# Softmax scale moved to ScalarE, and one maximum instruction for two head groups, in a fused attention, state-space and expert block

### Which function is being tuned?

```python
def _L0_xattn_ref(x, xf, ...):
    xn, xfn = _layernorm(x, ln_g, ln_b), _layernorm(xf, tln_g, tln_b)
    q = (xn @ q_w + q_b).reshape(B, T, H, dh)      # 16 heads of 32
    k = (xfn @ k_w + k_b).reshape(B, N, H, dh)     # N = 257
    v = (xfn @ v_w + v_b).reshape(B, N, H, dh)
    att = einsum('bthd,bnhd->btnh', q, k) / sqrt(dh)
    w = softmax(att, axis=2)
    return einsum('btnh,bnhd->bthd', w, v).reshape(B, T, D)

x = x + xattn(layernorm(x), ctx)
x = x + state_space_scan(layernorm(x))     # exp, softplus, a scan over 1024 positions
x = x + expert_mlp(layernorm(x))           # 8 experts, 2 chosen for each token, and a shared one
```

### Which lines change?

The two score banks become one tensor of two banks, and one reduction takes the negated maxima of two head groups from it: it waits for the later of the two scores. The four multiplications by the inverted sums go from VectorE to ScalarE, as activations with a scale per row, placed ahead of the copies of the values; ScalarE waits there for the inverted sums. VectorE keeps the reciprocal.

```diff
-        T0, T1, K0, K1, S0, S1, Y0, R0 = [bank(n) for n in ("T0", "T1", "K0", "K1", "S0", "S1", "Y0", "R0")]
+        T0, T1, K0, K1 = [bank(n) for n in ("T0", "T1", "K0", "K1")]
+        S01 = ctx.enter_context(nc.psum_tensor("S", [P, 2, 512], F32))
+        Y0, R0 = [bank(n) for n in ("Y0", "R0")]
+        S0, S1 = S01[:, 0, :], S01[:, 1, :]
@@ vector
             def maxima(b, p, blocks):
-                for m in blocks:
-                    dve.wait_ge(s_done, b * DB + m + 1)
-                    dve.tensor_reduce(neg_max[:, p, m:m + 1], SC[m % 2][:, 0:N], AX_X, ALU.max,
-                                      negate=True).then_inc(max_ready, 1)
-
-            def softmax_scale(b, p):
+                m = blocks[1]
+                dve.wait_ge(s_done, b * DB + m + 1)
+                dve.tensor_reduce(neg_max[:, p, m - 1:m + 1], S01[:, :, 0:N], AX_X, ALU.max, negate=True).then_inc(max_ready, 2)
+
+            def softmax_inverse(b, p):
                 dve.wait_ge(exp_done, (b + 1) * DB)
                 dve.reciprocal(prob_inv[:, p, :], prob_sum[:, p, :]).then_inc(inv_ready, 1)
-                dve.wait_ge(inv_ready, b + 1)
-                for m in range(DB):
-                    dve.tensor_scalar(prob[:, p, m, :], prob[:, p, m, :], prob_inv[:, p, m:m + 1], None,
-                                      ALU.mult).then_inc(prob_ready, 1)
@@ vector, step
                 if attend:
-                    softmax_scale(b, p)
+                    softmax_inverse(b, p)
@@ scalar, step
                 if now:
                     decay_exp(*now, range(0 if r == 3 else 8, NS))
                 if attend:
+                    act.wait_ge(inv_ready, b + 1)
+                    for m in range(DB):
+                        act.activation(prob[:, p, m, :], prob[:, p, m, :], ACT.Identity, scale=prob_inv[:, p, m:m + 1]).then_inc(prob_ready, 1)
                     for n in range(NT):
                         value_out(b, p, n)
```

### What does the profiler show before the change?

One profiled execution on the slowest core, in us unless ns is written; L12 is line 12 of the kernel. 1 busy time (PEld: TensorE's weight loads), 2 busy tenths in 40 slices (PEclk: granted clock), 3 DMA queues, 4 the chain that ended last, 5 costly groups with the idle time before them and its releaser, 6 DMA issues.

```text
span 1419.8 us, 19966 instructions
## 1 busy us (share of the span) xinstructions
PE 1246.9 (88%) x6502; PEld 954.6 (67%) x6503; DVE 932.6 (66%) x1403; ACT 716.4 (50%) x1726; POOL 92.8 (7%) x143
## 2 busy tenths in 40 slices
PE   3899999989898998989757589889999999999980
PEld 1477776767676776767533234388999889898970
DVE  7233349899898989998899830334555655557663
ACT  1255567676675767667645300134445444455550
POOL 5000000000000000000000040000000000000004
PEclk9999999999999999999868799999999999999995
DMA  6010020201102020200040042224556645566736
GB/s 220 3 52 27 16 96 17 87 25 46 56 14 96 15 85 25 73 27 28 35 153 30 0 147 83 71 86 126 182 157 201 201 124 173 170 201 197 232 119 196
DMA packets 153818, 138.14 MB, mean 97 GB/s; under 512 B 25138, under 2 KB 126820, under 8 KB 151588
## 3 DMA queue, kind: packets, MB, share of 16 engines
q1 hardware_dynamic: 150148, 125.22, 28.0%
q0 software_dynamic: 3616, 12.23, 2.5%
HBM read 122.54 MB, written 12.78 MB: 95 GB/s over the span
## 4 chain that ended last, share of the span: by engine, by line
PE 80%; DVE 10%; issue 4%; ACT 3%; POOL 2%; DMA 1%; DVEq 0%; POOLq 0%; ACTq 0%; SPq 0%
PE K L1351 12%; PE K L1359 11%; PE T L1530 10%; PE K L1530 10%; PE S L1538 8%; PE S L1369 4%; PE Y L1396 3%; PE R L1451 2%; PE K L1305 2%; PE Y L1538 2%; PE T L1414 2%; PE K L1414 2%; DVE work L780 2%; PE S L1515 2%; PE T L1337 2%
## 5 line engine op out<-in xcount | busy, mean ns | idle before, releaser
L1005 DVE TENSOR_TENSOR w_part<-ffn,w_part 128x1536 fp32r<-128x1536 f32 x91 | 159.6, 1756 | 91.1 <-ACT w_part L1257 90.6
L1351 PE MATMUL K<-work 128*128 128x257 f32 x768 | 179.9, 391 | 0.0
L1147 ACT ACTIVATE work<-work 128x124 f32<-128x124 f32 x512 | 157.7, 391 | 27.7 <-DVE work L786 21.0
L1359 PE MATMUL K<-work 128*128 128x512 f32 x384 | 170.0, 592 | 0.0
L1530 PE MATMUL T<-xgT,w_part 128*128 128x256 f32 (+1 forms) x1056 | 157.4, 299 | 10.4 <-issue 7.0
L1530 PEld LDWEIGHTS T<-xgT,w_part 128*128 128x128 f32 x1056 | 150.0, 191 | 20.9 <-issue 12.6
L1351 PEld LDWEIGHTS K<-work 128*128 128x128 f32 x768 | 146.5, 197 | 24.4 <-ACT work L1110 3.4
L1530 PE MATMUL K<-xgT,w_part 128*128 128x256 f32 (+1 forms) x1056 | 155.9, 297 | 0.0
L1257 ACT CAST w_part<-ffn 128x1536 fp32r<-128x1536 f32 x91 | 133.9, 1476 | 26.9 <-PE Y L1538 26.7
L1530 PEld LDWEIGHTS K<-xgT,w_part 128*128 128x128 f32 x1056 | 146.7, 191 | 0.0
L786 DVE TENSOR_TENSOR_SCAN work<-work 128x2048 f32<-128x2048 f32 x32 | 141.4, 4417 | 0.9 <-ACT work L1147 0.3
(11 more groups left out here) (195 smaller groups left out, 1746.3 us busy)
## 6 DMA issues: line engine op xcount, KB each, us to landing
ffn<-in_L_ffn_Wg SPq DMA_DIRECT2D x91, 256.0 KB, 2.9
ffn<-in_L_ffn_Wu SPq DMA_DIRECT2D x91, 256.0 KB, 3.1
ffn<-in_L_ffn_Wd SPq DMA_DIRECT2D x91, 256.0 KB, 3.6
work<-bc_scratch SPq DMA_DIRECT2D x16, 1024.0 KB, 4.6
work<-in_ctx SPq DMA_DIRECT2D x32, 384.0 KB, 3.2
ffn<-slot_rows SPq DMA_DIRECT2D x9, 768.0 KB, 4.6
slot_outs<-y_out SPq DMA_DIRECT2D x8, 512.0 KB, 3.4
x_sb<-in_x SPq DMA_DIRECT2D x2, 1024.0 KB, 6.8
```

What stands on the lines that cost most here:

```text
L1005: dve.tensor_tensor(w_part[:, c % WS, 1, :, :], w_raw[:, c % WS, :, :], w_part[:, c % WS, 0, :, :], ALU.subtract).then_inc(w_low, 1)
L1147: act.activation(later(decay[:, n, :]), later(dt[:, m, :]), ACT.Exp, scale=A_sb[:, m, n:n + 1]).then_inc(decay_ready, 1)
L1351: ins = mm(KV[m % 2][:, 0:N], k_w_sb[:, c, m * P:(m + 1) * P], ctxT[:, p, c, 0:N], start=(c == 0), stop=(c == CB - 1))
L1359: ins = mm(KV[n % 2][:, :], ctxT[:, p, c, n * P:(n + 1) * P], v_w_sb[:, c, :], start=(c == 0), stop=(c == CB - 1))
```

### What were the times without the change?

| | |
|---|---|
| time, median of 3 | 1420.4 us (1420.04 to 1420.82) |
| the profiled execution | 1421.54 us, span 1419.8 us |
| TensorE matmul busy | 1246.9 us (88%) |
| VectorE busy | 932.6 us (66%) |
| ScalarE busy | 716.4 us (50%) |
| from 300 to 600 us of the span (attention and state-space steps): TensorE, VectorE, ScalarE busy | 281.72, 272.51, 213.31 us |

### Faster or slower?

Slower: a run takes 0.94% more time than it did.

The changed kernel takes 1434.26 us (1433.46 to 1434.94) against 1420.61 us for the kernel before on the same chip: ratio 1.0094, 95% interval 1.0077 to 1.0112, or 13.6 us slower. The profiled execution took 1434.24 us, its span is 1432.4 us (before: 1421.54 and 1419.8). VectorE's busy time went from 932.6 to 891.2 us, ScalarE's from 716.4 to 770.0 us.

What follows compares the result with a forecast made beforehand. The prediction took TensorE as nearly always busy in the attention steps, VectorE almost as much. 18 x 0.4 = 7 us of delay less some 3 us for the clock made about 4 us slower: 1424 us, range 1413 to 1432.

Steps and rivals of the forecast that it cites:

- The main cause: Joint maximum waits for the second score: first exponential near 420.1 instead of 419.4, so scores 2 and 3 start later.
- the size of that delay: Scores 2 and 3 in a step: about 0.4 us lost, with TensorE's transposes between the score pairs ending at 420.7.
- the number of steps: 18 steps lose 0.4 us: r = 0 and r = 2 of seven groups, four of the first; r = 1, r = 3 hide it.
- The scale: Four scales on ScalarE ahead of the value copies: 1.5 us estimated, so the keys after r = 3 wait for ScalarE.
- VectorE's gain at the boundary: After r = 3: 1.14 us of scaling leaves VectorE ahead of the normalisation, so the context comes about 1 us earlier.
- a nought: Boundary after r = 3: 0 booked if the clock still drops, the earlier context being offset by keys waiting for ScalarE.
- The credit for the clock: Boundaries where TensorE's clock stays up: some 3 us set against the loss.

### Why was the prediction wrong?

The forecast was 1424 us with a range of 1413 to 1432, slower with chance 0.45. The direction was right; the time, 1434.26 us, lies outside the range. The loss of 13.6 us is over three times the 4 us that were booked, which were 7 us of delay in 18 of the 32 steps, less 3 us for a clock that stays up. (A step is one sequence, r its place in its group of four; the boundary is the place behind r = 3 where TensorE waits for the normalised context.)

**The main cause was named and undersized.** The joint maximum holds back the first exponential of a pair until both scores are written and a reduction of two blocks has run. The banks stay taken, and TensorE's scores of head groups 2 and 3 wait for them in all 32 steps (before: in 8). With the joint maximum alone (the scale left on VectorE) the kernel took 1435.76 us, ratio 1.0093 (1.0076 to 1.0110), the whole loss; with the scale on ScalarE alone 1421.36 us, ratio 0.9997. With the joint maximum only on head groups 2 and 3, whose exponentials TensorE does not soon wait for, nothing was lost (ratio 0.9989). In the trace the first exponential starts 2.03 instead of 1.26 us after the scores begin, and the steps with r = 2 and the five ahead of the state-space work become 0.5 to 0.8 us longer, mostly 0.55.

**The step that failed first: the size of that delay.** The prediction booked 0.4 us a step: the exponential 0.7 us later, less the time that TensorE spends on transposes between the two pairs of scores. Measured were 0.77 us for the exponential and 0.55 us for the step. The slack was overestimated: scores 2 and 3 had begun 2.28 us after the first ones, ahead of the 2.45 us at which the prediction had the transposes end, and now begin at 2.74 us. Only about 0.2 us of the 0.77 is hidden.

**The step that failed more: the number of steps.** It was taken that the boundary's wait absorbs the delay in the steps with r = 3. It does not. With the joint maximum alone the wait for the context stays at 4.3 us and the six steps with r = 3 are 3.82 us longer together, where nothing was booked. In five of them VectorE, ahead of the normalisation that TensorE waits for, waits itself for transposes that TensorE makes in the same step, and these begin 14.61 instead of 14.06 us into it, the same 0.55 us. The first of the six has no such transposes; there VectorE waits for the late exponentials (1.09 us, before 0.76). A wait absorbs a delay only if what it waits for is not delayed as well. That r = 1 hides it was right (0.26 us over seven steps). In r = 0 the delay was 0.26 us a step where the clock was no lower than before, less than booked; the rest of the 3.96 us there is the clock.

**The scale.** It was said that ScalarE's 1.5 us of scaling (measured: 1.70 us for four) would use up VectorE's gain at the boundary, since the keys would then wait for the value copies. The gain was used up, but in this way at one place only. With the scale alone the time did not change; in the profile the r = 3 steps were 3.83 us shorter and the r = 0 steps 6.39 us longer. At the first boundary, near 210 us, where the wait had been 2.40 us and the copies had no slack, the keys waited 2.71 us for the copies. In the changed kernel the step behind it took 22.97 instead of 19.07 us, in part because the clock fell as well (the keys took 8.12 instead of 5.47 us). At the other five boundaries the keys waited for the copies only once, 0.43 us in the changed kernel, and never with the scale alone; what was lost there is the clock, 0.64 to 0.69 over 8 us at four of the five with the scale alone (before: 0.79). With the copies put ahead of the scales after r = 3 the kernel took 1417.71 us, ratio 0.9973 (0.9963 to 0.9984) to the kernel before, against 1421.36 us with the scales ahead, so ScalarE's order did cost about 3.7 us; 1.5 us of it is the first boundary, and how the order acts at the others is not shown. The Trainium skill, "TensorE: Matmul & The Clock Gate", section "Architectural detail: the array is 16× 32×32, not 1× 128×128", states that ScalarE's queue is strictly first in, first out. The trace agrees: the copies start at 215.83 us, after the four scales from 214.23 us, though TensorE had left the value products by then for the outputs, at 208.41 us.

**The gain at VectorE's end was half of what was taken off, and a nought came out by luck.** The 1.14 us of scaling left the engine, but the wait for the context fell from 4.31 to 3.76 us only. With the scales gone VectorE sits idle 0.54 us for a reciprocal root that GpSimd computes; before, the scales had filled that time. In the changed kernel this 0.55 us at each boundary is then just cancelled by the joint maximum's 0.55 us. So the r = 3 steps sum to -0.02 us where 0 was booked, but only because two effects that the prediction did not have cancel.

**The credit for the clock was not paid.** Some 3 us had been set against the loss for boundaries where a shorter wait keeps TensorE's clock up. After waits of 3.65 to 3.77 us the granted clock over the next 8 us was 0.64 to 0.81 at the five boundaries behind the first, against 0.79 after 4.16 to 4.31 us: none kept the full clock in the changed kernel.

**What stays open.** The late start of the reduction and its length can be separated only in this order: two instructions that both wait for the later score cost 3.3 us (ratio 1.0023, 1.0013 to 1.0033), and joining them adds the other three quarters. How much the length would cost by itself, without the late start, was not tried. Nor was the combination of the joint maximum on groups 2 and 3 with the scale on ScalarE. Some 2.4 of the 14.3 us by which the profiled steps grew with the joint maximum alone are the clock (an estimate: the 3.96 us of r = 0 less 0.26 us for each of six steps); whether the joint maximum causes that part is not shown.

### What carries over to other kernels?

Joining two instructions saves one fixed cost on the engine that runs them, but it delays the first result to the last input; ask who waits for that first result. Here VectorE saved 0.15 us for each pair (two of 0.42 us became one of 0.69 us) while TensorE, the engine that bounds the stage, lost about 0.55 us in more than half of the steps, because a bank came free later. Join where the consumer is far, as for head groups 2 and 3, where it cost nothing.

When work is moved to another engine, put it behind whatever that engine owes to the bounding one: the same scales took 1421.36 us ahead of the value copies and 1417.71 us behind them.

### What did the runs show of the hardware?

A maximum over 257 fp32 elements from PSUM took 0.420 us, and one over two banks (514 elements) 0.692 us: so the two-bank instruction is 0.15 us shorter than two of the others. From these two lengths I estimate 1.06 ns for an element and 0.15 us for each instruction, if the second bank costs nothing by itself, which they cannot tell apart. The Trainium skill, "VectorE: DVE Perf Modes", section "The TRN2 errata — SBUF-src ops pay a fixed extra latency per instruction", gives 120 cycles and one for each element at 0.96 GHz for a PSUM source. An estimate from it is 0.39 and 0.66 us, both about 0.03 us below the measured lengths.

The granted clock after the same wait is not the same from kernel to kernel. After waits of 4.2 to 4.3 us TensorE ran the next 8 us at 0.79 in the kernel before, each time, and at 0.64 to 0.79 with the joint maximum on groups 2 and 3, and the step behind it took 19.24 to 20.38 us. With the scale on ScalarE alone one boundary of five kept 1.00 after a wait of 3.76 us, and four fell to 0.64 to 0.69 after 3.65 to 3.76 us. At the first boundary, where the waits are shorter, the next 8 us ran at 1.00 after 2.40, 2.68 and 2.89 us (the kernel before, the joint maximum on groups 2 and 3, the joint maximum alone), and at 0.79 after 2.63 us (two instructions that start late). A profile's step lengths behind such a wait can so differ by 1.1 us without any change of the work.
